# A macaron layer on one core: the score stage in five pieces instead of four, and a reordered end of the first stage

## The chip, the cores and the metric

The kernel runs on one core of a Trainium2 chip, the other cores idle. The metric is device time of one execution in microseconds, the median of several. The engines are named as the profile names them: PE (TensorE matmul), PEld (TensorE weight load), DVE (VectorE), ACT (ScalarE), POOL (GpSimd), SP (SyncE, which issues the DMAs).

## The reference, cut to what matters

```python
def ffn(x):                                   # W_r, W_k, W_v are 256x256
    x_prev = shift x by one token, zeros first
    xr, xk = mu_r*x + (1-mu_r)*x_prev, mu_k*x + (1-mu_k)*x_prev
    return sigmoid(xr @ W_r.T) * (square(relu(xk @ W_k.T)) @ W_v.T)

def attn(x):                                  # 16 heads of 16 columns, 4 batches of 2048 tokens
    q, k, v = split(x @ qkv_w.T + qkv_b)
    q, k = rotary(q), rotary(k)
    p = softmax(q @ k.T * 16**-0.5)
    return (p @ v) @ proj_w.T + proj_b

x = x + 0.5 * ffn(layernorm(x))
x = x + attn(layernorm(x))
x = x + 0.5 * ffn(layernorm(x))               # x is 4 x 2048 x 256, float32
```

## The kernel before

There are three stages. The **first stage** walks over 16 chunks of 512 tokens: normalise, the first feed-forward layer, normalise again, the projections to q, k and v, rotary, and a split of q and k into a high and a low part, all stored to a scratch tensor. From chunk 8 on it also carries row maxima of the first heads (`early_max` on PE, `early_maximum` on DVE), since those need stored keys and queries only. The last chunk is written out by hand (`last_steps`, LAST = 15, one version for each engine). The **attention stage** has 64 heads (16 heads times 4 batches), `HEADCOUNT`, and each head 16 steps `s`, one for each block of 128 keys. The **third stage** is the second feed-forward layer.

One step of the attention stage does this for its 128 keys against all 2048 queries. PE makes the transposed scores (line 1271, contraction 50) in four pieces of 512 queries, here S0 to S3; each piece fills one PSUM bank. ACT takes the exponential of each piece (line 798) into `probs`, which has two buffers in turn. PE multiplies the four quarters of `probs` with the values (line 1298, `add_values`, eight matmul records, here AV); it may start when the last exponential of the step is done. Beside that, PE makes plain scores for a later head (line 1099, `max_pair`, two pairs in a step, 1024 columns each), and DVE reduces each pair to a row maximum (line 900). The maxima become the shift that keeps the exponentials in range.

PSUM has eight banks: four for the pairs (`m_ps`), three for the ring of score pieces (`RING = 3`), one for the sum of AV. `ring_turns` lists every use of the ring in PE's order, turn k takes bank 4 + k % 3, and `bank_free` makes PE wait until the turn three places earlier is done. `lookahead` says how many pieces of the next step are issued within a step: 3. From step 12 of head 62 on (`WIDE_FROM`) there are no more maxima and the ring has seven banks (later five).

PE is in order. Its order in step s, before: AV(s-1), any small product of the previous head (attention transpose at step 4, projection at step 6, shift transpose at step 13), S3(s), pair, S0(s+1), S1(s+1), pair, S2(s+1). By the ring rule S3(s) waits for the exponential of S0(s), and S2(s+1) for that of S3(s). Matmuls with a contraction of 50 or 48 take one or the other half of the array's rows (partitions from 0 or from 64 up), so that two of them can be under way side by side.

Of the kernel before, what the change touches and what calls it, by code (L numbers as in the profile page):

```python
# [26 lines left out]
P = 128  # L27
# [12 lines left out]
STACK = 3 * HD  # L40
# [57 lines left out]
def lookahead(n, s):  # L98

    if n == HEADCOUNT - 1 and s >= OPEN_STEP - 1:  # L100
        return 4
    return 6 if (n, s) >= WIDE_FROM else 3


def ring_turns():

    turns, ends, issued = [("score", 0, 0, j) for j in range(3)], {}, 3
    first = {}
    for n in range(HEADCOUNT):
        for s in range(KB):  # L110
# [3 lines left out]
            end = min(UNITS * n + QC * (s + 1) + lookahead(n, s), UNITS * HEADCOUNT)  # L114
            ends[n, s] = max(end, issued)
            turns += [("score", u // UNITS, u % UNITS // QC, u % QC) for u in range(issued, end)]
# [22 lines left out]
def macaron(nc, x, wqkv_t, bqk, bv2, wp_t, pb, wr_t, wk_t, wv_t, mu, cos, sin, ident, out):  # L139
# [8 lines left out]
    with ctx:  # L148
# [210 lines left out]
        def _(sp):  # L359
# [73 lines left out]
            def step1(c):  # L433
                if 2 <= c < CHUNKS:
                    store_low(c - 2)
# [62 lines left out]
        def _(pool):  # L498
# [28 lines left out]
            def last_low_halves():  # L527
                pool.wait_ge(high_s, 2 * CHUNKS)
                pool.wait_ge(low_s, 2 * LAST)
                for a in range(2):  # L530
                    part = rot_last[:, a, :, :]
# [80 lines left out]
            last_low_halves()  # L612
# [16 lines left out]
        def _(act):  # L629
# [72 lines left out]
            def high_halves(c, a):  # L702
                act.wait_ge(rot_s, 2 * c + 1 + a)
                if c:
                    act.wait_ge(hi_st, HALF_ST * c)
# [73 lines left out]
            def head(n, b, h):  # L779
                for s in range(KB):  # L780
                    if n == 0 and s == 1:
# [4 lines left out]
                    for j in range(QC):  # L786
                        if j == QC - 1:
# [7 lines left out]
                        act.wait_ge(sps, UNITS * n + QC * s + j + 1)  # L795
# [24 lines left out]
        def _(dve):  # L820
# [110 lines left out]
            def rotate(c):  # L931
                if c == 0:
                    dve.wait_ge(w_ld_a, W_LD_A)
                for a in range(2):
# [4 lines left out]
                    if a == 0 and has(c + 2):  # L939
# [27 lines left out]
            def step1(c):  # L967
# [8 lines left out]
                if has(c + 1):  # L976
                    mix_k(f1, c + 1)
                if has(c - 1):
                    rotate(c - 1)
                elif has(c + 1):  # L980
                    mix_r(f1, c + 1)
# [5 lines left out]
            def last_steps():  # L987
# [18 lines left out]
                early_maximum(CHUNKS, 1)  # L1006
                low_halves(LAST - 1)
# [411 lines left out]
```

## Time and profile before

| what | value |
|---|---|
| median of 3 runs | 3406.54 us (3402.99 to 3410.3) |
| the profiled execution, its own time | 3402.01 us |
| its span, first to last instruction | 3399.7 us |
| PE busy | 3342.8 us, 98% |
| DVE busy | 2936.2 us, 86% |
| ACT busy | 2487.9 us, 73% |
| mean granted TensorE clock | 0.996 of 2.4 GHz |

Matmul records hold the time that a pipelined matmul spends in the array, two at a time overlap, and a wait is seen mostly at the weight load in front of the matmul. So a PE that is busy for 98% can still be waiting: the rows on PEld tell.

### The profile page before, as it was taken

How to read it: one execution, taken by the hardware profiler on the slowest of the kernel's cores; microseconds unless marked ns; L12 is line 12 of the kernel's file. 1: busy time of each engine (PE TensorE's matmuls, PEld its weight loads, DVE VectorE, ACT ScalarE, POOL GpSimd, SP SyncE). 2: the span in 40 equal slices, each digit the busy share in tenths (PEclk: the TensorE clock that was granted, in tenths of full speed). 3: DMA queues.
4: the chain of work that ended last, by engine and by line, in shares of the span. 5: the costliest groups of instructions: out<-in, count | busy, mean ns of one | idle time of the engine just before them, and what ended most of it. 6: DMA issues, size and time to landing. Idle time of an engine off the chain costs nothing.

```text
span 3399.7 us, 50344 instructions
## 1 busy us (share of the span) xinstructions
PE 3342.8 (98%) x19008; PEld 1471.6 (43%) x19008; DVE 2936.2 (86%) x3286; ACT 2487.9 (73%) x4825; POOL 556.3 (16%) x603
## 2 busy tenths in 40 slices
PE   8999899999999999999999999999999999999999
PEld 5655533333333333333333333333333333333377
DVE  7888788888888888888888888888888888888587
ACT  5655467777777777777777777777777777777743
POOL 3333311111111111111111111111111111111100
PEclk9999989999999999999999999999999999999999
DMA  5232221111111111111111111111111111110011
GB/s 201 105 131 95 106 91 56 41 39 40 40 40 40 41 41 42 42 42 40 41 42 42 42 42 42 42 42 42 41 40 42 41 40 39 40 40 18 1 50 50
DMA packets 196114, 177.63 MB, mean 52 GB/s; under 512 B 136608, under 2 KB 166560, under 8 KB 183328
## 3 DMA queue, kind: packets, MB, share of 16 engines
q1 hardware_dynamic: 194768, 173.56, 16.0%
q8 instruction: 150, 2.46, 0.3%
q10 hardware_dynamic: 1104, 0.85, 0.1%
q14 instruction: 92, 0.75, 0.1%
HBM read 121.84 MB, written 50.33 MB: 51 GB/s over the span
## 4 chain that ended last, share of the span: by engine, by line
PE 94%; DVE 2%; issue 1%; ACT 1%; POOL 0%; DMA 0%; SPq 0%; ACTq 0%; POOLq 0%; DVEq 0%
PE ps L1271 32%; PE ps L1298 30%; PE ps L1099 16%; PE ps L1076 7%; PE ps L1152 3%; PE ps L1127 2%; PE ps L1311 2%; PE ps L1069 1%; PE ps L1305 1%; DVE mx L900 1%; ACT probs L798 0%; PE ps L1234 0%; DVE gate L889 0%; ACT xn L670 0%; DVE bn L831 0%
## 5 line engine op out<-in xcount | busy, mean ns | idle before, releaser
L900 DVE TENSOR_REDUCE mx<-ps 128x1 f32<-128x1024 f32 x2048 | 2411.4, 1218 | 330.4 <-PE ps L1099 328.0
L798 ACT ACTIVATE probs<-ps 128x512 f32<-128x512 f32 x4096 | 2113.9, 604 | 470.0 <-PE ps L1271 464.2
L1271 PE MATMUL ps<-q_slot,k_slot 50*128 50x512 f32 x4096 | 1497.7, 448 | 2.8 <-issue 1.0
L1099 PE MATMUL ps<-k_slot,q_slot 48*128 48x512 f32 x4096 | 1234.0, 445 | 18.6 <-DVE mx L900 14.2
L1271 PEld LDWEIGHTS ps<-q_slot,k_slot 50*128 50x128 f32 x4096 | 679.3, 185 | 1216.1 <-ACT probs L798 1095.5
L1298 PE MATMUL ps<-probs,vsl 128*32 128x512 f32 x8192 | 1092.7, 605 | 1.1 <-ACT probs L798 0.9
L1099 PEld LDWEIGHTS ps<-k_slot,q_slot 48*128 48x128 f32 x4096 | 516.3, 185 | 92.6 <-issue 33.2
L568 POOL TENSOR_TENSOR rowsum<-oT,minus_one 128x16 f32<-128x16 f32 x64 | 186.5, 2915 | 634.3 <-DVE oT L1027 634.3
L1298 PEld LDWEIGHTS ps<-probs,vsl 128*32 128x32 f32 x8192 | 161.2, 108 | 254.5 <-ACT probs L798 201.1
L585 POOL TENSOR_TENSOR xres<-y_sb,xres 128x256 f32<-128x256 f32 x64 | 47.3, 739 | 764.2 <-ACT y_sb L773 764.2
L560 POOL CAST shift<-negmax 128x16 fp32r<-128x16 f32 x64 | 12.7, 198 | 965.9 <-DVE negmax L907 965.9
L648 ACT ACTIVATE relu<-ps 128x512 f32<-128x512 f32 x64 | 38.3, 598 | 156.1 <-PE ps L1127 156.1
L1076 PE MATMUL ps<-w_v,kact 128*128 128x256 f32 x512 | 119.5, 385 | 2.7 <-ACT kact L655 1.7
L1127 PE MATMUL ps<-xk,w_k 128*128 128x512 f32 x256 | 118.0, 604 | 3.7 <-DVE xk L866 3.7
L1152 PE MATMUL ps<-x2T,w_qkv 128*128 128x512 f32 x240 | 111.7, 610 | 8.6 <-ACT x2T L681 4.8
L512 POOL TENSOR_TENSOR rstd<-veps,minus_half 128x4 f32<-128x4 f32 x48 | 61.2, 1276 | 311.8 <-DVE veps L843 311.8
L524 POOL TENSOR_TENSOR prod<-qkpre,sin_t 128x512 f32<-128x512 f32 x64 | 89.5, 1421 | 113.5 <-ACT qkpre L687 113.5
L1076 PEld LDWEIGHTS ps<-w_v,kact 128*128 128x128 f32 x512 | 97.7, 192 | 18.7 <-issue 2.5
L687 ACT ACTIVATE qkpre<-ps,b_qk 128x512 f32<-128x512 f32 x64 | 44.0, 688 | 75.6 <-PE ps L1152 75.6
L831 DVE BATCH_NORM_STATS2 bn<-xres 128x6 f32<-128x256 f32 x192 | 67.2, 413 | 22.5 <-issue 22.1
L773 ACT ACTIVATE y_sb<-ps 128x256 f32<-128x256 f32 x64 | 24.7, 385 | 74.0 <-PE ps L1311 74.0
L921 DVE SCALAR_TENSOR_TENSOR rot<-ps,b_qk,cos_t 128x512 f32<-128x512 f32 x60 | 43.5, 744 | 39.1 <-ACT qkpre L687 33.7
(70 smaller groups left out, 1599.2 us busy)
## 6 DMA issues: line engine op xcount, KB each, us to landing
q_slot<-qk_scr SPq DMA_DIRECT2D x128, 256.0 KB
k_slot<-qk_scr SPq DMA_DIRECT2D x128, 256.0 KB
qk_scr<-high SPq DMA_DIRECT2D x32, 512.0 KB, 4.8
q_slot<-qk_scr SPq DMA_DIRECT2D x128, 128.0 KB
k_slot<-qk_scr SPq DMA_DIRECT2D x128, 128.0 KB
qk_scr<-rot SPq DMA_DIRECT2D x30, 512.0 KB, 3.0
v_scr<-vout SPq DMA_DIRECT2D x16, 512.0 KB, 3.0
out<-xres SPq DMA_DIRECT2D x16, 512.0 KB, 2.9
```

The costliest lines, as they stand in the source:

```text
L524: last = nc.gpsimd.tensor_tensor(prod[:, a, half, :], qkpre[:, a, 1 - half, :], sin_t[:, span], ALU.mult)
L568: nc.gpsimd.tensor_tensor(rowsum[:, :], oT[:, :, HD], minus_one[:, :], ALU.pow).then_inc(rs_s, 1)
L798: nc.scalar.activation(probs[:, s % 2, j, :], bank(("score", n, s, j)), ACT.Exp, scale=SCALE).then_inc(exps, 1)
L831: last = nc.vector.bn_stats(bn[:, w, t, :], xres[:, CT * c + t, :])
L900: nc.vector.tensor_reduce(mx[:, b % 2, pair // 2, pair % 2:pair % 2 + 1], m_ps[:, k:k + 2, :].rearrange("p a n -> p (a n)"), AX.X, ALU.max ...
L1076: last = nc.tensor.matmul(to[:, t // 2, (t % 2) * DIM:(t % 2 + 1) * DIM], lhsT[:, ko, t * P:(t + 1) * P], w[:, ko, cols], start=ko == 0, s ...
L1099: return nc.tensor.matmul(m_ps[:, kc % 2 if PAIRS * n + u // 2 < EARLY_PAIRS else kc, :], q_slot[n % BATCH][rows, qb * P:(qb + 1) * P].bit ...
L1127: last = nc.tensor.matmul(k_ps[:, mo, :], w_k[:, ko, mo * P:(mo + 1) * P], xk[:, par, ko, :], start=ko == 0, stop=ko == KO - 1)
L1152: last = nc.tensor.matmul(k_ps[:, u % 2, :], w_qkv[:, ko, u * P:(u + 1) * P], transposed_x2(c)[:, ko, :], start=ko == 0, stop=ko == KO - 1)
L1271: nc.tensor.matmul(bank(("score", n, s, j)), k_slot[b][rows, s * P:(s + 1) * P].bitcast(F32R), q_slot[b][rows, j * 512:(j + 1) * 512].bitc ...
L1298: last = nc.tensor.matmul(o_ps[VCOLS * j:VCOLS * (j + 1), :], vsl[:, n % BATCH, s, :], probs[:, s % 2, j, :], start=s == 0, stop=s == KB - 1)
L1311: last = nc.tensor.matmul(to, attnT[:, ko, :], w_p[:, ko, :], start=ko == 0, stop=ko == KO - 1)
```

## The change

Score pieces. `QUERIES = (512, 512, 512, 256, 256)`: each step has five pieces S0 to S4, and five exponentials. The order on PE becomes AV(s-1), small product, S4(s), S0(s+1), pair, S1(s+1), pair, S2(s+1), S3(s+1). `lookahead` becomes 4, the ring stays at three banks. S0 and S2 stand on partitions from 64 up, S1, S3 and S4 on those from 0 up; the second pair swaps its halves (`flip`).

First stage. On DVE the mixing `mix_r` of chunks 9 to 15 stands ahead of `rotate` instead of inside it. On SP the loads of the keys of head 1 stand at the start of step 15 instead of behind `store_low(13)`. The low halves of chunk 14 move from DVE to POOL. Head 1 enters the attention stage with 5 of its pairs done instead of 8 (`AHEAD_FIRST = 10` units), and steps 0 to 2 of head 0 do three pairs each. `add_sines` of chunk 15 moves behind the maxima of steps 0 and 1 of head 0, `high_halves` of chunk 15 from step 1 to step 3.

```diff
+QUERIES = (512, 512, 512, 256, 256)
+PIECES = len(QUERIES)
+PIECE_AT = [sum(QUERIES[:j]) for j in range(PIECES)]
+PIECE_ROWS = (1, 0, 1, 0, 0)
+AHEAD_FIRST = 10
 def max_units(n, step):
+    if n == 0:
+        todo = [(1, u) for u in range(AHEAD_FIRST, UNITS)] + [(2, u) for u in range(AHEAD_UNITS)]
+        begin = 4 * step + 2 * min(step, 3)
+        return todo[begin:begin + (6 if step < 3 else 4)]
 def lookahead(n, s):
-    return 6 if (n, s) >= WIDE_FROM else 3
+    return 6 if (n, s) >= WIDE_FROM else PIECES - 1
...
 # SP, step1
+                if c == LAST:
+                    batch_stored(1)
+                    sp.wait_ge(f1.rps, 2 * LAST)
+                    for half in (0, TILE):
+                        load_keys(0, 1, half)
                 if 2 <= c < CHUNKS:
                     store_low(c - 2)
...
                 if c == LAST:
-                    batch_stored(1)
-                    sp.wait_ge(f1.rps, 2 * LAST)
-                    for half in (0, TILE):
-                        load_keys(0, 1, half)
                     sp.wait_ge(f1.kps, 2 * CHUNKS)
                     for half in (0, TILE):
                         load_queries(0, 1, half)
...
 # POOL, step1
+                if c == CHUNKS:
+                    sine_products(c - 1, 0)
+                    low_halves(c - 2)
+                    sine_products(c - 1, 1)
+                    return
...
 # ACT, head
-                    if n == 0 and s == 1:
+                    if n == 0 and s == 3:
                         high_halves(LAST, 0)
                         high_halves(LAST, 1)
...
-                        nc.scalar.activation(probs[:, s % 2, j, :], bank(("score", n, s, j)), ACT.Exp,
+                        to = probs[:, s % 2, :, :].rearrange("p j n -> p (j n)")[:, PIECE_AT[j]:PIECE_AT[j] + QUERIES[j]]
+                        nc.scalar.activation(to, bank(("score", n, s, j))[:, 0:QUERIES[j]], ACT.Exp,
                                              scale=SCALE).then_inc(exps, 1)
...
 # DVE, rotate and step1
-                    if a == 0 and has(c + 2):
+                    if a == 0 and c + 1 < EARLY_STEP:
                         mix_r(f1, c + 2)
...
-                if has(c + 1):
-                    mix_k(f1, c + 1)
+                mix_k(f1, c + 1)
+                if c == 0 or c >= EARLY_STEP:
+                    mix_r(f1, c + 1)
...
 # DVE, last_steps
-                early_maximum(CHUNKS, 1)
-                low_halves(LAST - 1)
-                early_maximum(CHUNKS, 1)
+                early_maximum(CHUNKS, 2)
                 cosine_product(LAST, 2)
                 cosine_product(LAST, 3)
-                add_sines(LAST, 0)
-                maximum(1, 1, EARLY_PAIRS - PAIRS)
-                add_sines(LAST, 1)
-                for pair in range(EARLY_PAIRS - PAIRS + 1, AHEAD_UNITS // 2):
+                for pair in range(EARLY_PAIRS - PAIRS, AHEAD_FIRST // 2):
                     maximum(1, 1, pair)
...
 # DVE, head
+                    if n == 0 and s < 2:
+                        add_sines(LAST, s)
...
 # PE, score_unit and head
-                rows = slice(TILE * (j % 2), TILE * (j % 2) + FULL)
+                rows = slice(TILE * PIECE_ROWS[j], TILE * PIECE_ROWS[j] + FULL)
...
-                    score_unit(n, s, QC - 1)
+                    score_unit(n, s, PIECES - 1)
+                    next_score(n, s, 0)
                     if units:
                         u, of = units[0][1], n + units[0][0]
                         max_pair(of, u)
-                    next_score(n, s, 0)
                     next_score(n, s, 1)
                     if units:
                         u += 2
-                        max_pair(of, u)
+                        max_pair(of, u, 1)
                     next_score(n, s, 2)
+                    next_score(n, s, 3)
+                    if len(units) > 4:
+                        max_pair(of, u + 2)
```

## Rows read from the trace of the kernel before

**Rows 1.** The page, part 4 (chain that ended last), by engine and line.
```profile
PE 94%; DVE 2%; issue 1%; ACT 1%; POOL 0%; DMA 0%; SPq 0%; ACTq 0%; POOLq 0%; DVEq 0%
```

**Rows 2.** Waits, 700 to 3100 us: who waited for whom, total us, times, longest.
```profile
PEld ps L1271 <- ACT probs L798: 953.9, 1606, 0.8
...
ACT probs L798 <- PE ps L1271: 398.3, 775, 0.6
DVE mx L900 <- PE ps L1099: 270.6, 718, 1.3
```

**Rows 3.** Timeline of ACT, one step: start, duration, instruction, idle before.
```profile
1704.63 2.07 ACT L798 ACTIVATE probs<-ps 128x512 f32<-128x512 f32 x4 [0.54 <-PE ps L1271]
1707.24 0.60 ACT L798 ACTIVATE probs<-ps 128x512 f32<-128x512 f32 x1 [0.54 <-PE ps L1271]
```

**Rows 4.** Timeline of PEld, the same step.
```profile
1705.28 0.18 PEld L1271 LDWEIGHTS ps<-q_slot,k_slot 50*128 50x128 f32 x1 [0.42 <-ACT probs L798]
1705.70 0.16 PEld L1298 LDWEIGHTS ps<-probs,vsl 128*32 128x32 f32 x8 [0.24 <-ACT probs L798]
1706.70 0.18 PEld L1271 LDWEIGHTS ps<-q_slot,k_slot 50*128 50x128 f32 x1 [0.84 <-ACT probs L798]
```

**Rows 5.** Timeline of ACT over steps of head 62, with one small product each.
```profile
3148.51 0.38 ACT L767 ACTIVATE attnT<-ps 128x256 f32<-128x256 f32 x1 [0.49 <-PE ps L1305]
3148.95 2.06 ACT L798 ACTIVATE probs<-ps 128x512 f32<-128x512 f32 x4
...
3155.22 2.06 ACT L798 ACTIVATE probs<-ps 128x512 f32<-128x512 f32 x4
...
3168.26 2.07 ACT L798 ACTIVATE probs<-ps 128x512 f32<-128x512 f32 x4 [0.54 <-PE ps L1271]
```

**Rows 6.** Timeline of ACT with seven banks, where it seldom waits.
```profile
3187.76 0.38 ACT L767 ACTIVATE attnT<-ps 128x256 f32<-128x256 f32 x1
3188.05 4.02 ACT L798 ACTIVATE probs<-ps 128x512 f32<-128x512 f32 x8
3192.94 0.39 ACT L773 ACTIVATE y_sb<-ps 128x256 f32<-128x256 f32 x1 [0.88 <-PE ps L1311]
3193.22 8.43 ACT L798 ACTIVATE probs<-ps 128x512 f32<-128x512 f32 x17
3201.44 1.20 ACT L641 ACTIVATE xnT<-ps 128x512 f32<-128x512 f32 x2
3202.96 9.91 ACT L798 ACTIVATE probs<-ps 128x512 f32<-128x512 f32 x20 [0.33 <-PE ps L1298]
```

**Rows 7.** Timeline of PE in chunk 12: columns halved, and the pair that waits.
```profile
348.03 3.70 PE L1152 MATMUL ps<-x2T,w_qkv 128*128 128x512 f32 x8
353.25 0.50 PE L1099 MATMUL ps<-k_slot,q_slot 48*128 48x512 f32 x2 [1.52 <-DVE mx L900]
353.68 3.72 PE L1076 MATMUL ps<-w_qkv,x2T 128*128 128x256 f32 x16
```

**Rows 8.** Timeline of DVE in the same chunk.
```profile
344.68 1.42 DVE L866 SCALAR_TENSOR_TENSOR xk<-xr_even,mus,xnT 128x512 f32<-128x512 f32 x2
346.78 0.75 DVE L921 SCALAR_TENSOR_TENSOR rot<-ps,b_qk,cos_t 128x512 f32<-128x512 f32 x1 [0.69 <-ACT qkpre L687]
348.43 0.75 DVE L921 SCALAR_TENSOR_TENSOR rot<-ps,b_qk,cos_t 128x512 f32<-128x512 f32 x1 [0.90 <-ACT qkpre L687]
349.10 2.87 DVE L874 SCALAR_TENSOR_TENSOR xr_even<-xr_even,mus,xnT 128x512 f32<-128x512 f32 x2
351.90 1.21 DVE L900 TENSOR_REDUCE mx<-ps 128x1 f32<-128x1024 f32 x1
```

**Rows 9.** Timeline of SP and PE: the loads of head 1 and the pair behind them.
```profile
389.39 1.26 SPq L412 DMA_DIRECT2D vsl<-v_scr  x1
...
399.13 0.69 SPq L400 DMA_DIRECT2D k_slot<-qk_scr  x1
...
403.79 0.62 SPq L397 DMA_DIRECT2D q_slot<-qk_scr  x1
...
424.20 0.49 PE L1099 MATMUL ps<-k_slot,q_slot 48*128 48x512 f32 x2 [3.52 <-issue]
```

**Rows 10.** Timeline of DVE at the entry of the attention stage.
```profile
437.09 0.75 DVE L921 SCALAR_TENSOR_TENSOR xnT<-ps,b_qk,cos_t 128x512 f32<-128x512 f32 x1 [0.75 <-ACT qkpre L687]
...
442.28 0.68 DVE L929 TENSOR_TENSOR xnT<-xnT,prod 128x512 f32<-128x512 f32 x1
442.89 6.87 DVE L900 TENSOR_REDUCE mx<-ps 128x1 f32<-128x1024 f32 x6
451.81 2.36 DVE L900 TENSOR_REDUCE mx<-ps 128x1 f32<-128x1024 f32 x2 [2.06 <-PE ps L1099]
455.88 4.82 DVE L900 TENSOR_REDUCE mx<-ps 128x1 f32<-128x1024 f32 x4 [1.71 <-PE ps L1099]
```

**Rows 11.** Timeline of ACT at the entry of the attention stage.
```profile
446.54 0.60 ACT L798 ACTIVATE probs<-ps 128x512 f32<-128x512 f32 x1 [8.02 <-PE ps L1271]
447.03 1.99 ACT L706 ACTIVATE high<-xnT 128x1024 fp32r<-128x1024 f32 x2
```

More of the change, by code:

```diff
@@ L101, in lookahead @@
         return 4
-    return 6 if (n, s) >= WIDE_FROM else 3
+    return 6 if (n, s) >= WIDE_FROM else PIECES - 1
 def ring_turns():
-    turns, ends, issued = [("score", 0, 0, j) for j in range(3)], {}, 3
+    turns, ends, issued = [("score", 0, 0, j) for j in range(PIECES - 1)], {}, PIECES - 1
     first = {}
@@ L113, in ring_turns @@
                 turns.append((misc_turn(n, s), n, s, None))
-            end = min(UNITS * n + QC * (s + 1) + lookahead(n, s), UNITS * HEADCOUNT)
+            end = min(PIECES * (KB * n + s + 1) + lookahead(n, s), PIECES * KB * HEADCOUNT)
             ends[n, s] = max(end, issued)
-            turns += [("score", u // UNITS, u % UNITS // QC, u % QC) for u in range(issued, end)]
+            turns += [("score", u // PIECES // KB, u // PIECES % KB, u % PIECES) for u in range(issued, end)]
             issued = ends[n, s]
@@ L611, in _ @@
             pool.wait_ge(f1.out, 2 * CHUNKS)
-            last_low_halves()
+            low_halves(LAST)
             head_steps(head)
@@ L703, in high_halves @@
                 act.wait_ge(rot_s, 2 * c + 1 + a)
+                if c == LAST:
+                    act.wait_ge(low_s, 2 * c)
                 if c:
@@ L785, in head @@
                         evacuate_T(f2, 0)
-                    for j in range(QC):
-                        if j == QC - 1:
+                    for j in range(PIECES):
+                        if j == PIECES - 1:
                             misc = misc_turn(n, s)
@@ L1093, in max_pair_free, with max_unit @@
                     pe.wait_ge(mxd, pair - 1)
-            def max_unit(n, u):
+            def max_unit(n, u, flip):
                 qb, kc = u // QC, u % QC
-                rows = slice(TILE * (kc % 2), TILE * (kc % 2) + STACK)
+                rows = slice(TILE * ((kc + flip) % 2), TILE * ((kc + flip) % 2) + STACK)
                 return nc.tensor.matmul(m_ps[:, kc % 2 if PAIRS * n + u // 2 < EARLY_PAIRS else kc, :],
@@ L1269, in score_unit @@
                 bank_free(("score", n, s, j))
-                rows = slice(TILE * (j % 2), TILE * (j % 2) + FULL)
-                nc.tensor.matmul(bank(("score", n, s, j)), k_slot[b][rows, s * P:(s + 1) * P].bitcast(F32R),
-                                 q_slot[b][rows, j * 512:(j + 1) * 512].bitcast(F32R), start=True, stop=True).then_inc(sps, 1)
-            wide_units = iter(range(ENDS[HEADCOUNT - 2, 11], UNITS * HEADCOUNT))
+                rows = slice(TILE * PIECE_ROWS[j], TILE * PIECE_ROWS[j] + FULL)
+                nc.tensor.matmul(bank(("score", n, s, j))[:, 0:QUERIES[j]], k_slot[b][rows, s * P:(s + 1) * P].bitcast(F32R),
+                                 q_slot[b][rows, PIECE_AT[j]:PIECE_AT[j] + QUERIES[j]].bitcast(F32R),
+                                 start=True, stop=True).then_inc(sps, 1)
+            wide_units = iter(range(ENDS[HEADCOUNT - 2, 11], PIECES * KB * HEADCOUNT))
             left = [ENDS[HEADCOUNT - 2, 11]]
@@ L1295, in add_values @@
                         pe.wait_ge(o_read, n)
-                pe.wait_ge(exps, UNITS * n + QC * s + QC)
+                pe.wait_ge(exps, PIECES * (KB * n + s + 1))
                 for j in range(QC):
@@ L1317, in _ @@
             pe.wait_ge(f1.out, 2 * CHUNKS)
-            for j in range(QC - 1):
+            for j in range(PIECES - 1):
                 score_unit(0, 0, j)
@@ L1353, in head @@
                         u += 2
-                        max_pair(of, u)
+                        max_pair(of, u, 1)
                     next_score(n, s, 2)
-            max_pair(1, 2 * (EARLY_PAIRS - PAIRS))
-            for u in range(2 * (EARLY_PAIRS - PAIRS) + 2, AHEAD_UNITS, 2):
+                    next_score(n, s, 3)
+                    if len(units) > 4:
+                        max_pair(of, u + 2)
+            for u in range(2 * (EARLY_PAIRS - PAIRS), AHEAD_FIRST, 2):
                 max_pair(1, u)
```

22 lines of the change are left out of this document (10 added, 12 removed).

## The prediction, made before the changed kernel ran

> **What bounds the kernel now.** I read the views in this order: the chain, the waits, one step engine by engine, then the places of the first stage that the diff touches. The chain that ended last is PE for 94% of the span [rows 1], so at first sight PE is simply full. The waits say otherwise: in the 2400 us from 700 to 3100, PE's weight loads for score pieces waited 953.9 us for exponentials, while ACT waited 398.3 us for score pieces and DVE 270.6 us for pairs [rows 2]. PE and ACT wait for each other, in turn, and nobody is full. That is a ring, and its length is the length of a step.
>
> The ring can be read off one step. ACT starts the exponential of S3(s) at 1704.63 [rows 3]; it takes 0.60 (the lone last row of the same group shows that duration), so it ends at 1705.23. The weight load of S2(s+1), which needs that exponential's bank, starts at 1705.28, the first weight load of AV(s) at 1705.70, that of S3(s+1) at 1706.70 [rows 4], and the exponential of S3(s+1) at 1707.24 [rows 3]. As edges: exponential 0.60, signal 0.05, S2 until AV can begin 0.42, AV 1.00, S3 until its exponential begins 0.54. Sum 2.61, and five undisturbed steps from 3155.22 to 3168.26 give 2.608 each [rows 5]. The ring explains the step with nothing left over. Everything else (the other exponentials, both pairs, DVE's 2.36 us of reductions in a step, as the two of 451.81 [rows 10]) fits inside it.
>
> **The ring after the change.** Three banks and five pieces: S3(s+1) is turn 5(s+1)+3, three turns earlier is S0(s+1). So S3(s+1) waits for the exponential of S0 of its own block, and AV(s), behind it on an in-order PE, waits along, although its own inputs were ready one exponential earlier. Behind AV(s) stands S4(s+1), then S0(s+2). ACT takes the exponential of S4(s+1) and then that of S0(s+2), which releases S3(s+2). One turn of the new ring is: exponential of S4, from its start to that of the next one; exponential of S0, 0.60; signal 0.05; S3 until AV; AV 1.00; S4 until its exponential.
>
> Against the old ring this adds one term and shortens two.
>
> Added: the start-to-start time of a 256-column exponential. No row shows one, but ACT's 256-column copies out of PSUM with an exponential right behind are the same shape: 3187.76 to 3188.05 and 3192.94 to 3193.22, so 0.29 and 0.28 [rows 6]; I take 0.285. Bounds: half of a 512-column exponential, (9.91 - 0.60) / 19 = 0.49 [rows 6], so 0.245, if there is no fixed cost at all; and 0.44, as from 3148.51 to 3148.95 [rows 5], where the next exponential in truth awaits its scores. I stay at 0.285, because it is measured with ACT not waiting.
>
> Shortened: S3 until AV, and S4 until its exponential, each by the time of 256 columns in PE. Eight matmul records of 512 columns take 3.70 and sixteen of 256 columns take 3.72 [rows 7], so 0.45 against 0.23: time goes with columns. These float32 records are two passes; the score matmuls are one pass, so 256 columns are about 0.11. Twice that is 0.22. Bounds: 0 (if only latency counted) and 0.22; the proportion seen speaks for the upper end.
>
> So the step changes by +0.285 - 0.22 = +0.065 us, from 2.61 to about 2.67. Bounds: +0.025 with the cheapest exponential, +0.22 with the dearest.
>
> The Trainium skill, page "ScalarE: Activation LUTs", section "What ACT_TABLE_LOAD costs", prices an ACTIVATE with immediate scale and bias at 186 ns + 0.833 ns per element, with back-to-back ones overlapping by 93 ns. By it, 256 columns would be 0.306 from start to start, the step +0.086, and the whole 21 us longer than my sum; it is a rule against splitting. The trace's 0.38 for a copy of 256 columns [rows 6] lies a little under its 0.399.
>
> What could hide the +0.065? PE has slack in the new step: after S4, all of S0, two pairs, S1 and S2 are four more pairings at about 0.22 (half of the 0.45 above), done some 1.1 after AV, while S3 is released at 0.43 + 0.285 + 0.60 + 0.05 = 1.37. DVE needs 2.36 of 2.67. Neither is late next, so neither pays or gains. What the change was able to remove (ACT's wait of 0.54 in a step [rows 3]) stays: in the 0.05 + 0.31 + 1.00 + 0.43 = 1.79 after the exponential of S0, ACT has S1, S2 and S3, about 0.49 + 0.49 + 0.29 = 1.27, and then stands still for 0.5 again. The small products at steps 4, 6 and 13 lie between AV and the last piece both before and after and cost the same.
>
> Steps in this regime: 62 heads of 16, and 12 of head 62, are 1004; I leave out the first four: 1000 x 0.065 = **+65 us**. In the last 20 steps, with five and seven banks, ACT runs nearly without waits [rows 6], and a step costs 3 x 0.49 + 2 x 0.285 in place of 4 x 0.49, so +0.08: 20 x 0.08 = **+1.6 us**.
>
> **The first stage.** Mixing: in chunk 12 the second pair on PE waits 1.52 for DVE, whose reduction of the first pair stands behind `mix_r`, at 349.10 for 2.87 [rows 7, 8]. Ahead of `rotate` it fills a gap of 0.69 after `xk` ends at 346.10 and pushes the first `rot` back by about 0.8; PE's third projection unit then starts some 0.25 later, and the wait of 1.52 goes. Net 1.25, in the six chunks 9 to 14 that show it: **-7.5 us** (bounds -3, if the pushed `rot` is late all along, and -9).
>
> Keys: PE waits 3.52 for the loads of head 1 until 424.20 [rows 9]; nothing shows as the releaser but loads. Their eight issues run from 399.13 to 403.79, so the last landing is 20 us behind the last issue. Keys can go about 8 us sooner, as SP's issue before them is over at 390.65, queries about 2.9 sooner, since they no longer stand behind four key issues of 0.69. If the last issue counts, 2.9 of the 3.52 goes: **-3 us** (bounds 0, if the stores now behind the keys hold DVE up, and -3.5).
>
> Entry: from the end of the last `rot` at 437.84, DVE does two `add_sines` and pairs 3 to 15 until 460.70, with idle gaps of 2.06 and 1.71 [rows 10]. The same work with no gaps is 13 x 1.18 + 4 x 0.65 = 17.9, so until about 455.8, as steps 0 to 2 become bound by DVE; the two `high_halves`, 1.99 of ACT's time [rows 11], now at step 3, can take a good third of the 4.9 back. **-3 us** (bounds +1, -5). The later `add_sines` let SP load head 2 a few us later, and its pairs are wanted at step 12 of head 0, 30 us on: covered; without that cover it would cost the delay itself, once.
>
> **Sum.** 3402.0 + 65 + 1.6 - 7.5 - 3 - 3 = 3455 for the profiled execution. The median of the runs is 4.5 above that execution, so 3459 on the scale of the median, 1.5% slower.
>
> **The rivals.**
> *Forecast, 0.76:* as above. Its own range on the median's scale: 1000 x 0.03 with all gains of the first stage, 3406.5 + 30 + 1.6 - 17.5 = 3421, to 1000 x 0.1 with few, 3406.5 + 100 + 1.6 - 2 = 3506.
> *Faster, 0.12:* AV does not stand behind all of S3. If AV's weight loads and first products ran under the short S3, that edge would fall from 0.31 to about 0.17 (the weight load of S3 alone is 0.18 [rows 4]), and the step would change by 0.065 - 0.14 = -0.075: 3402 - 75 + 1.6 - 13.5 = 3315. It decides from an edge about 0.05 shorter than mine. Against it: now AV begins 0.42 after S2's weight load, that is behind its weights and its columns. For it: no row shows a short score piece.
> *Nothing to see, 0.07:* the exponential at its lower bound and the first stage at its best: 3402 + 25 + 1.6 - 17.5 = 3411, or 3416 on the median's scale; a little more and it is within 0.2%. That bound is what I take for the limit of a measurement of this kernel.
> *Dear, 0.05:* a short exponential at 0.44: 3402 + 220 + 1.6 - 13.5 = 3610. Against it: the 0.29 and 0.28 [rows 6].
>
> The range leaves out Dear and Faster, 0.17, and reaches from just under the third case, 3404, to the forecast's dear end, 3506. Faster by over 0.2%: 0.12. Within: 0.07. Slower: 0.81.
>
> **What would show it.** Right: groups of five exponentials that start 2.67 apart, ACT still idle for about 0.5 before S4's, and the weight load of a score piece that waits for ACT just ahead of AV; a 256-column exponential of about 0.38. First exponential of head 0 some 10 us sooner; no 1.5 us waits of pairs for DVE in chunks 9 to 14. Wrong: AV that starts before S3's columns are through, a step under 2.6, or DVE without idle time in the steps. The most likely cause of a miss is an edge that no row shows: the short piece ahead of AV, or the short exponential ahead of S0's.

## The result, and the profile after

The changed kernel takes 3435.43 us (median of 4 runs, 3432.15 to 3436.31) against 3404.93 us for the kernel before beside it. The ratio is 1.0084, with an interval of 1.0069 to 1.0099, so it is slower by 0.84%. That is the sign that was forecast, inside the range given, and 24 us under the 3459 predicted. The profiled execution has a span of 3434.2 us and a time of 3436.31 us, 34.3 above that of the kernel before.

The chain that ended last is still mostly PE [rows 1]. ACT has gone from 1% to 3%:

```profile
PE 92%; DVE 3%; ACT 3%; issue 2%; DMA 0%; POOL 0%; SPq 0%; ACTq 0%; DVEq 0%; POOLq 0%
```

The waits of the changed kernel, 700 to 3100 us, answer to [rows 2] (total us, times, longest). PE still waits for exponentials and ACT still waits for scores. Each total is a little smaller and neither is gone:

```profile
PEld ps L1285 <- ACT probs L816: 862.5, 1597, 0.8
...
ACT probs L816 <- PE ps L1285: 370.0, 708, 0.5
DVE mx L918 <- PE ps L1113: 299.0, 707, 1.4
```

One step on ACT, the answer to [rows 3]. The groups have five exponentials now. The first is S4, with 256 columns, and ACT still stands idle for half a microsecond before it. (The first two groups are 2.87 apart, since the small product of the shift stands between them.)

```profile
1705.46 2.13 ACT L816 ACTIVATE probs<-ps 128x256 f32<-128x256 f32 x5 [0.53 <-PE ps L1285]
...
1708.33 2.13 ACT L816 ACTIVATE probs<-ps 128x256 f32<-128x256 f32 x5
1710.98 2.13 ACT L816 ACTIVATE probs<-ps 128x256 f32<-128x256 f32 x5 [0.52 <-PE ps L1285]
```

And the same step on PEld, the answer to [rows 4]. The weight load that waits just ahead of AV is that of S3, and S4 stands behind AV:

```profile
1709.25 0.18 PEld L1285 LDWEIGHTS ps<-q_slot,k_slot 50*128 50x128 f32 x1 [0.30 <-ACT probs L816]
1709.56 0.16 PEld L1313 LDWEIGHTS ps<-probs,vsl 128*32 128x32 f32 x8
1710.56 0.19 PEld L1285 LDWEIGHTS ps<-q_slot,k_slot 50*128 50x128 f32 x2 [0.84 <-ACT probs L816]
...
1711.90 0.18 PEld L1285 LDWEIGHTS ps<-q_slot,k_slot 50*128 50x128 f32 x1 [0.31 <-ACT probs L816]
```

The ring can be walked in these rows. S3 until AV: 1709.25 to 1709.56, 0.31. AV: to 1710.56, 1.00. S4 until its exponential: to 1710.98, 0.42. From there, through the exponentials of S4 and S0 and the signal, to the next S3 at 1711.90: 0.92. Sum 2.65, and the last two groups start 2.65 apart.

For the whole attention stage three starts are enough. ACT of the kernel before, step 3 of head 0 (its other end, 3168.26, stands in [rows 5]):

```profile
458.12 2.07 ACT L798 ACTIVATE probs<-ps 128x512 f32<-128x512 f32 x4 [0.60 <-PE ps L1271]
```

ACT of the changed kernel, the same step, the step behind it, and step 11 of head 62:

```profile
441.72 2.37 ACT L816 ACTIVATE probs<-ps 128x256 f32<-128x256 f32 x5 [0.87 <-PE ps L1285]
445.32 2.13 ACT L816 ACTIVATE probs<-ps 128x256 f32<-128x256 f32 x5 [1.23 <-PE ps L1285]
...
3201.16 2.13 ACT L816 ACTIVATE probs<-ps 128x256 f32<-128x256 f32 x5 [0.53 <-PE ps L1285]
```

The first stage gives 458.12 - 441.72 = 16.4 us. The next 1000 steps take 2759.4 instead of 2710.1, so they cost 49.3. From there to the last exponential another 1.9 is lost, and 0.3 comes back in the tail: -16.4 + 49.3 + 1.9 - 0.3 = +34.5.

Of the 49.3, the undisturbed step explains 44.5: averaged over heads 3 to 59 it is 2.652 us against 2.607. The other 4.8 had not been predicted. About 0.9 of it is the step right behind the first of these starts: 445.32 - 441.72 = 3.60 instead of 2.65, with a granted clock of 0.77 from 442 to 448. The other 3.9 fall at the turn from head 1 to head 2. SP, then PEld of the changed kernel there:

```profile
513.42 1.34 SPq L428 DMA_DIRECT2D q_slot<-shiftT  x2
```

```profile
518.32 0.18 PEld L1285 LDWEIGHTS ps<-q_slot,k_slot 50*128 50x128 f32 x1 [0.84 <-ACT probs L816]
520.35 0.28 PEld L1285 LDWEIGHTS ps<-q_slot,k_slot 50*128 50x128 f32 x1 [1.84 <-issue]
...
522.35 0.20 PEld L1313 LDWEIGHTS ps<-probs,vsl 128*32 128x32 f32 x8 [0.24 <-ACT probs L816]
...
526.26 0.20 PEld L1313 LDWEIGHTS ps<-probs,vsl 128*32 128x32 f32 x8 [0.22 <-issue]
...
530.15 0.16 PEld L1313 LDWEIGHTS ps<-probs,vsl 128*32 128x32 f32 x8 [0.19 <-issue]
```

PE waits 1.84 for the shift rows of head 2, which SP sends into `q_slot` from 513.42 on. Behind that wait the steps are 3.9 us long, with the granted clock at half, as the next fence shows (busy us of each engine, granted clock, DMA share, GB/s):

```profile
510.00:520.00 10.00, 8.70 (x57) 3.64 (x53) 7.88 (x8) 7.08 (x18) 1.11 (x3) 0.99 0.25 60
520.00:530.00 10.00, 9.62 (x42) 5.18 (x42) 6.04 (x6) 5.54 (x12) 4.23 (x3) 0.50 0.12 33
530.00:540.00 10.00, 10.00 (x68) 4.14 (x68) 8.80 (x8) 7.88 (x20) 0.00 (x0) 1.00 0.22 92
```

The kernel before has a wait of 1.41 at the same turn, with the clock at 1.00 behind it:

```profile
534.14 0.21 PEld L1271 LDWEIGHTS ps<-q_slot,k_slot 50*128 50x128 f32 x2 [1.41 <-issue]
```

There the turn costs 1.0 us over undisturbed steps, in the changed kernel 4.9.

In the first stage, PE of the changed kernel in chunk 12 [rows 7] no longer waits for a pair, and DVE has done `mix_r` (line 892) ahead of the first `rot` [rows 8]. First PE, then DVE:

```profile
344.53 3.70 PE L1166 MATMUL ps<-x2T,w_qkv 128*128 128x512 f32 x8 [0.16 <-DVE rot L939]
348.16 0.50 PE L1113 MATMUL ps<-k_slot,q_slot 48*128 48x512 f32 x2
```

```profile
342.40 1.41 DVE L892 SCALAR_TENSOR_TENSOR xr_even<-xr_even,mus,xnT 128x512 f32<-128x512 f32 x2
343.73 0.75 DVE L939 SCALAR_TENSOR_TENSOR rot<-ps,b_qk,cos_t 128x512 f32<-128x512 f32 x1
```

The keys of head 1 are asked for at 385.15, and their first pair has no wait ahead of it [rows 9]. SP, then PE:

```profile
385.15 1.24 SPq L409 DMA_DIRECT2D k_slot<-qk_scr  x1
```

```profile
412.30 0.50 PE L1113 MATMUL ps<-k_slot,q_slot 48*128 48x512 f32 x2
```

### The profile page after: what moved, and what is told of

Its sections match the earlier page's. It is cut to its first block, busy times and chain, and to the rows that moved or that the text cites. A ratio compares the mean times of both kernels' runs of the same rounds, so it can differ in the third digit from the quotient of the medians.

```text
span 3434.2 us, 53417 instructions
## 1 busy us (share of the span) xinstructions
PE 3390.7 (99%) x20032; PEld 1591.1 (46%) x20032; DVE 2927.0 (85%) x3284; ACT 2545.1 (74%) x5849; POOL 556.3 (16%) x605
## 4 chain that ended last, share of the span: by engine, by line
PE 92%; DVE 3%; ACT 3%; issue 2%; DMA 0%; POOL 0%; SPq 0%; ACTq 0%; DVEq 0%; POOLq 0%
PE ps L1285 33%; PE ps L1313 29%; PE ps L1113 14%; PE ps L1090 7%; PE ps L1166 3%; PE ps L1141 2%; PE ps L1326 2%; ACT probs L816 2%; PE ps L1083 1%; PE ps L1320 1%; DVE bn L849 0%; DVE mx L918 0%; PE ps L1248 0%; DVE rot L968 0%; DVE gate L907 0%
## 5 line engine op out<-in xcount | busy, mean ns | idle before, releaser
L816 ACT ACTIVATE probs<-ps 128x512 f32<-128x512 f32 (+1 forms) x5120 | 2180.1, 523 | 443.2 <-PE ps L1285 439.5
L1285 PE MATMUL ps<-q_slot,k_slot 50*128 50x512 f32 (+1 forms) x5120 | 1723.4, 430 | 5.7 <-ACT probs L816 2.4
L1285 PEld LDWEIGHTS ps<-q_slot,k_slot 50*128 50x128 f32 x5120 | 756.3, 184 | 1213.4 <-ACT probs L816 1013.2
L1113 PE MATMUL ps<-k_slot,q_slot 48*128 48x512 f32 x4096 | 925.4, 412 | 1.6 <-DVE mx L918 1.5
L1113 PEld LDWEIGHTS ps<-k_slot,q_slot 48*128 48x128 f32 x4096 | 408.1, 186 | 128.2 <-DVE mx L918 24.2
L1090 PEld LDWEIGHTS ps<-w_v,kact 128*128 128x128 f32 x512 | 96.5, 190 | 18.2 <-issue 2.5
L534 POOL TENSOR_TENSOR prod<-qkpre,sin_t 128x512 f32<-128x512 f32 x64 | 86.4, 1372 | 108.2 <-ACT qkpre L702 108.2
```

The costliest lines, as they stand in the source:

```text
L534: last = nc.gpsimd.tensor_tensor(prod[:, a, half, :], qkpre[:, a, 1 - half, :], sin_t[:, span], ALU.mult)
L816: nc.scalar.activation(to, bank(("score", n, s, j))[:, 0:QUERIES[j]], ACT.Exp, scale=SCALE).then_inc(exps, 1)
L1090: last = nc.tensor.matmul(to[:, t // 2, (t % 2) * DIM:(t % 2 + 1) * DIM], lhsT[:, ko, t * P:(t + 1) * P], w[:, ko, cols], start=ko == 0, s ...
L1113: return nc.tensor.matmul(m_ps[:, kc % 2 if PAIRS * n + u // 2 < EARLY_PAIRS else kc, :], q_slot[n % BATCH][rows, qb * P:(qb + 1) * P].bit ...
L1285: nc.tensor.matmul(bank(("score", n, s, j))[:, 0:QUERIES[j]], k_slot[b][rows, s * P:(s + 1) * P].bitcast(F32R), q_slot[b][rows, PIECE_AT[j ...
```

## The experiments

The theory under test: a step is a ring of PE and ACT, and its length follows from which piece sits at each place of the ring. The first stage is a separate, one-time gain. The rivals: AV is not tied to S3, or five pieces cost by their number, wherever the short ones are.

### The first stage alone

The four pieces of 512 queries and PE's old order in a step are put back, and everything else of the change stays.

```diff
-QUERIES = (512, 512, 512, 256, 256)
+QUERIES = (512, 512, 512, 512)
-PIECE_ROWS = (1, 0, 1, 0, 0)
+PIECE_ROWS = (0, 1, 0, 1)
...
                     score_unit(n, s, PIECES - 1)
-                    next_score(n, s, 0)
                     if units:
                         u, of = units[0][1], n + units[0][0]
                         max_pair(of, u)
+                    next_score(n, s, 0)
                     next_score(n, s, 1)
                     if units:
                         u += 2
-                        max_pair(of, u, 1)
+                        max_pair(of, u)
                     next_score(n, s, 2)
-                    next_score(n, s, 3)
```

> All of the change except the pieces: four pieces of 512 and the old order of PE in a step, the new first stage with five pairs done before head 0 and three pairs in its steps 0 to 2. Ring theory: the step stays at 2.607 us; the whole is shorter by what the entry into the attention stage gained in the changed kernel (the last exponential of step 3 of head 0 begins at 441.7 us there, 458.1 before), so 16 us shorter than before, about 3389 us. Rival, a cost for each piece: the same here, since there are four.

Measured: 3382.69 us against 3402.11, ratio 0.994 (0.9928 to 0.9953). The gain is 19 us, more than expected. The step is 2.606, as in the kernel before, and step 3 of head 0 starts 18.5 us sooner.

### The pieces alone

The order of the first stage is put back: `mix_r`, the key loads, the low halves, the maxima ahead and the `add_sines`.

```diff
-AHEAD_FIRST = 10
...
-                    if a == 0 and c + 1 < EARLY_STEP:
+                    if a == 0 and has(c + 2):
                         mix_r(f1, c + 2)
...
-                    if n == 0 and s == 3:
+                    if n == 0 and s == 1:
```

> Only the five pieces, with the first stage of before. Ring theory: step 2.65 us in place of 2.607, so 1000 x 0.045 and about 2 us for the last twenty steps, 3405 + 47 to 52 = about 3455 us. Rival, a cost for each piece: the same, 2.65; this run only separates the two halves of the change.

Measured: 3451.19 us, ratio 1.0139 (1.0125 to 1.0153), step 2.652. By the two ratios the pieces cost 1.4% and the first stage gives back 0.6%. Their product, 1.0078, is within the interval of the whole change, so no effect of one half on the other shows at that resolution.

### The short piece at another place

Still five pieces, two of them short, but the third is short and the fourth is not. S3, the piece ahead of AV, has 512 queries again.

```diff
-QUERIES = (512, 512, 512, 256, 256)
+QUERIES = (512, 512, 256, 512, 256)
```

> The changed kernel with pieces of 512, 512, 256, 512 and 256 queries: the piece ahead of the value product has 512 columns again, S2 has 256. Same number of pieces, exponentials and columns. Ring theory: only the edge from S3 to the value product grows, from 0.309 to 0.428, so the step goes from 2.65 to 2.77 and the whole to about 3435 + 119 = 3554 us. Rival, a cost for each piece: 2.65 and about 3435 us.

Measured: 3547.4 us, ratio 1.0422 (1.0403 to 1.0441), step 2.765. The number of pieces, their sizes and the work are those of the changed kernel, and only the place moved. On PEld of this kernel the edge from S3 to AV is 0.42 again instead of 0.31:

```profile
1706.79 0.18 PEld L1285 LDWEIGHTS ps<-q_slot,k_slot 50*128 50x128 f32 x1 [0.31 <-ACT probs L816]
1707.21 0.16 PEld L1313 LDWEIGHTS ps<-probs,vsl 128*32 128x32 f32 x8 [0.24 <-issue]
```

The rival that prices pieces by their number falls. So does the one in which AV is not tied to S3: its columns count in full.

### The added exponential alone

The kernel before, with the exponential of S3 done as two instructions of 256 columns. No score piece changes; PE's two waits for exponentials count the added one.

```diff
-                        nc.scalar.activation(probs[:, s % 2, j, :], bank(("score", n, s, j)), ACT.Exp,
-                                             scale=SCALE).then_inc(exps, 1)
+                        for half in ((slice(0, 512),) if j < QC - 1 else (slice(0, 256), slice(256, 512))):
+                            nc.scalar.activation(probs[:, s % 2, j, half], bank(("score", n, s, j))[:, half], ACT.Exp,
+                                                 scale=SCALE).then_inc(exps, 1)
...
-                    pe.wait_ge(exps, UNITS * n + QC * s + j + 1)
+                    pe.wait_ge(exps, (QC + 1) * (KB * n + s) + (j + 1 if j < QC - 1 else QC + 1))
...
-                pe.wait_ge(exps, UNITS * n + QC * s + QC)
+                pe.wait_ge(exps, (QC + 1) * (KB * n + s + 1))
```

> The kernel before with one edit: the exponential of S3 is taken in two halves of 256 columns; score products, order on PE and first stage as before. It measures by itself the one term that the change adds to the ring. Ring theory: in place of one exponential of 0.599 the ring has the start-to-start time of a half, 0.281, and a half's duration, 0.386: the step goes from 2.607 to 2.675 and the whole by 1000 x 0.068 + about 1.6, to about 3472 us. If instead a fifth exponential only filled ACT's idle time of 0.54 in a step, the step and the time would stay at about 3402 us.

Measured: 3463.83 us against 3405.68, ratio 1.0173 (1.0158 to 1.0189), step 2.667. The old ring grows by 0.06, which is 0.28 + 0.38 in place of 0.60. Cutting one exponential in two costs 0.06 on the ring. In the changed kernel the added short exponential costs 0.27, since that of S0 stays long, and the two short score pieces give back 0.23 of it.

### The value product one piece sooner

`lookahead` 3 instead of 4: AV(s) stands behind S2(s+1) rather than behind S3(s+1), and S3 and S4 follow it. The halves of the array that pieces and pairs take are set anew, so that neighbours alternate.

```diff
-PIECE_ROWS = (1, 0, 1, 0, 0)
+PIECE_ROWS = (0, 1, 0, 0, 1)
...
-    return 6 if (n, s) >= WIDE_FROM else PIECES - 1
+    return 6 if (n, s) >= WIDE_FROM else PIECES - 2
...
-                        if j == PIECES - 1:
+                        if j == PIECES - 2:
...
+                    score_unit(n, s, PIECES - 2)
                     score_unit(n, s, PIECES - 1)
                     next_score(n, s, 0)
                     if units:
                         u, of = units[0][1], n + units[0][0]
-                        max_pair(of, u)
+                        max_pair(of, u, 1)
                     next_score(n, s, 1)
                     if units:
                         u += 2
-                        max_pair(of, u, 1)
+                        max_pair(of, u)
                     next_score(n, s, 2)
-                    next_score(n, s, 3)
```

> The changed kernel with three pieces ahead instead of four: S3 and S4 both stand behind the product with the values, which then waits only for the exponential of its own last piece (through S2 of the next step). The rows of the array of pieces and pairs are set so that neighbours alternate. Same five pieces, same exponentials. Ring theory: one turn is exponential of S3 to that of S4 0.281, exponential of S4 0.386, signal 0.05, S2 until the value product 0.43, value product 0.995, S3 until its exponential 0.42, sum 2.56: 0.09 under the changed kernel, 0.045 under before; about 3435 - 90 = 3345 us. Rival, a cost for each piece (one more instruction on ACT, one more product on PE): 2.65 again, about 3435 us.

Measured: 3391.61 us, ratio 0.9964 (0.995 to 0.9978). The undisturbed step is 2.550, as the ring said, but the total missed by 47 us. Five steps of each head are longer by 0.12 to 0.17 (at steps 1, 4, 6, 7 and 14), and the step with the projection takes 3.77. A long step and the next on ACT of this kernel:

```profile
1708.06 2.13 ACT L816 ACTIVATE probs<-ps 128x256 f32<-128x256 f32 x5 [0.43 <-PE ps L1285]
1710.79 2.13 ACT L816 ACTIVATE probs<-ps 128x256 f32<-128x256 f32 x5 [0.60 <-PE ps L1285]
1713.34 2.13 ACT L816 ACTIVATE probs<-ps 128x256 f32<-128x256 f32 x5 [0.43 <-PE ps L1285]
```

The cause lies in PEld and DVE of the same step. The second pair (line 1113, at 1708.70) stands ahead of S2 on PE, and its bank is free only when DVE has reduced the pair two places earlier. DVE runs four reductions without a gap, because the projection had held the pairs up:

```profile
1708.50 0.18 PEld L1285 LDWEIGHTS ps<-q_slot,k_slot 50*128 50x128 f32 x1 [0.44 <-ACT probs L816]
1708.70 0.19 PEld L1113 LDWEIGHTS ps<-k_slot,q_slot 48*128 48x128 f32 x2
1708.81 0.19 PEld L1285 LDWEIGHTS ps<-q_slot,k_slot 50*128 50x128 f32 x1
1709.37 0.16 PEld L1313 LDWEIGHTS ps<-probs,vsl 128*32 128x32 f32 x8 [0.37 <-ACT probs L816]
```

```profile
1706.29 4.62 DVE L918 TENSOR_REDUCE mx<-ps 128x1 f32<-128x1024 f32 x4 [1.81 <-PE ps L1113]
```

So the ring was right, and what was missed is a second ring, PE's pairs with DVE. It has 2.36 us of work in a step of 2.55 and joins the first where a pair that stands between the exponential's release and AV is still waiting for DVE.

### The pairs sooner as well

The same kernel with the first pair one place earlier, ahead of S0. The second pair stays where it was, between S1 and S2 (the expectation speaks of both). The first pair also takes the other half of the array.

```diff
                     score_unit(n, s, PIECES - 1)
-                    next_score(n, s, 0)
                     if units:
                         u, of = units[0][1], n + units[0][0]
-                        max_pair(of, u, 1)
+                        max_pair(of, u)
+                    next_score(n, s, 0)
                     next_score(n, s, 1)
```

> As the run with three pieces ahead, with both pairs one score piece sooner in PE's order: the first pair right behind S3 and S4, the second behind S0 and S1 as before. If the long steps of that run (2.71 and 2.67 where 2.55 is the rule) come from the second pair waiting for DVE in front of S2, then DVE, which gets its first pair 0.2 to 0.3 sooner in each step, is late less often: between all of the loss gone (about 0.7 us a head, 45 us, so about 3347 us) and a third of it (3377 us). If they come from something else, 3391 us again.

Measured: 3336.36 us, ratio 0.9795 (0.9781 to 0.9808), step 2.552 with no longer ones between. The long steps are gone although the second pair still stands ahead of S2. DVE gets the first pair sooner, has freed the bank in time, and takes its reductions two and two. This bears out the reading of the run before, though what the other half of the array does was not tried by itself:

```profile
1706.11 2.35 DVE L918 TENSOR_REDUCE mx<-ps 128x1 f32<-128x1024 f32 x2 [0.40 <-PE ps L1113]
1708.65 2.36 DVE L918 TENSOR_REDUCE mx<-ps 128x1 f32<-128x1024 f32 x2 [0.19 <-PE ps L1113]
```

### The short pieces around the block

One line of the changed kernel: the short pieces are the first and the last. The order and `lookahead` stay.

```diff
-QUERIES = (512, 512, 512, 256, 256)
+QUERIES = (256, 512, 512, 512, 256)
```

> The changed kernel with pieces of 256, 512, 512, 512 and 256 queries and nothing else: the released exponential S0 is now the short one, the piece ahead of the value product has 512 columns. Ring theory: 0.281 + 0.386 + 0.05 + 0.43 + 0.995 + 0.42 = 2.56 for a step, 0.09 under the changed kernel: 3435 - 90 = 3345 us, if pairs do not come into the ring; the second pair stands ahead of S2 and S3, so where DVE is late (after a small product or the transpose of the output), steps of about 2.7 as in the run with three pieces ahead are possible, five a head, which would give back up to 55 us. Rival, a cost for each piece: 2.65, 3435 us.

Measured: 3334.96 us, ratio 0.9794 (0.9781 to 0.9808), step 2.551, 10 us better than expected. Two steps on its ACT:

```profile
1708.38 2.13 ACT L816 ACTIVATE probs<-ps 128x256 f32<-128x256 f32 x5 [0.42 <-PE ps L1285]
1710.94 2.13 ACT L816 ACTIVATE probs<-ps 128x256 f32<-128x256 f32 x5 [0.43 <-PE ps L1285]
1713.49 2.27 ACT L816 ACTIVATE probs<-ps 128x256 f32<-128x256 f32 x5 [0.42 <-PE ps L1285]
```

The ring says why: S3 is long again (0.42 until AV instead of 0.31), but the exponential that frees its bank is the short one of S0 (0.38 instead of 0.60). The ring is 0.28 + 0.38 + 0.05 + 0.42 + 1.00 + 0.42 = 2.55. This version beats the changed kernel by 2.9% and the kernel before by 2.1%.

### The mixing back

The first stage alone, with `mix_r` inside `rotate` again in chunks 9 to 15.

```diff
-                    if a == 0 and c + 1 < EARLY_STEP:
+                    if a == 0 and has(c + 2):
                         mix_r(f1, c + 2)
...
-                if c == 0 or c >= EARLY_STEP:
+                if c == 0:
                     mix_r(f1, c + 1)
```

> The run with the first stage alone, with the mixing of chunks 9 to 15 put back inside the rotation. My step of the prediction: six waits of a pair for DVE, 1.25 us each net, so 7.5 us longer than that run, about 3390 us. If the mixing is hidden anyway, 3383 us.

Measured: 3394.99 us, ratio 0.997 (0.9959 to 0.9982). Four starts of the same feed-forward product, from 300 to 400 us, show the period of a chunk. First the changed kernel, then this one (duration min/median/max, first and last start):

```profile
L1141 PEld LDWEIGHTS ps<-xk,w_k x32: 186/190/190, 304.3 to 386.4; 128*128 128x128 f32 x32
```

```profile
L1141 PEld LDWEIGHTS ps<-xk,w_k x32: 186/190/190, 307.3 to 393.7; 128*128 128x128 f32 x32
```

82.1 against 86.4 over three chunks, so 1.4 us a chunk. In the kernel before it is 306.7 to 393.1, also 86.4. So the new place of `mix_r` is what shortened the chunks.

### The key loads back

The first stage alone, with the loads of the keys behind `store_low(13)` again.

```diff
-                if c == LAST:
-                    batch_stored(1)
-                    sp.wait_ge(f1.rps, 2 * LAST)
-                    for half in (0, TILE):
-                        load_keys(0, 1, half)
...
                 if c == LAST:
+                    batch_stored(1)
+                    sp.wait_ge(f1.rps, 2 * LAST)
+                    for half in (0, TILE):
+                        load_keys(0, 1, half)
                     sp.wait_ge(f1.kps, 2 * CHUNKS)
```

> The new first stage with the old score pieces, but the first keys of head 0 are asked for behind the store of the last lower half again, as in the kernel before; the three pairs of products in head 0 and the new places of the mixing stay. The theory that the early request removes a wait: the wait of 3.5 us ahead of TensorE's first transpose of keys comes back, the granted clock falls behind it, and the time is 3 to 6 us above the new first stage alone (3382.7): 3386 to 3389. The rival, that the request is hidden by the mixing that now ends sooner: 3383, within 1 us. Together with the run that took the mixing back (3395.0) the two parts should add up to the gain of 19.4 us of the first stage, with a rest of 1 to 5 us for the three pairs in head 0 and the clock.

The keys moved here are those of head 1, and what waits for them is the first pair of head 1, not a transpose.

Measured: 3396.41 us (3388.76 to 3401.53, 12 runs), ratio 0.9977 (0.9968 to 0.9986). That is 14 us above the first stage alone, not 3 to 6, and both answers were wrong. On SP the first load of keys is issued at 391.31, 7.8 us sooner than in the kernel before [rows 9]. PE reaches the pair 9.5 us sooner (411.19, against 420.68), so it waits longer:

```profile
391.31 0.69 SPq L409 DMA_DIRECT2D k_slot<-qk_scr  x1
```

```profile
409.31 1.88 PE L1165 MATMUL ps<-relu,w_qkv 128*128 128x512 f32 x4
416.85 0.80 PE L1112 MATMUL ps<-k_slot,q_slot 48*128 48x512 f32 x2 [5.66 <-issue]
```

From that issue to the pair it is 25.5 us, and in the kernel before 25.1 [rows 9]. The data take the same time, so a faster mixing turns into a longer wait unless the request moves too.

The two runs with one part back can be compared at the first exponential of head 0. It starts at 436.95 in the kernel before, 422.26 in the first stage alone, 430.75 with the mixing back and 430.56 with the keys back. So the mixing is worth 8.5 us when the keys are early (430.75 - 422.26), but 6.4 when they are late (436.95 - 430.56): the wait has grown from 3.52 to 5.66, by 2.1. The two parts do not add up, since each is worth more with the other in place.

In the medians the two runs lose 12 and 14 us, more than the 19 that there were to lose. Much of that lies in the heads behind: from step 3 of head 0 on, heads 0 and 1 take 91.8 and 92.0 us in these two kernels, 86.4 in the first stage alone. Part of that is the clock. Three starts on ACT with the keys back:

```profile
447.39 2.08 ACT L815 ACTIVATE probs<-ps 128x512 f32<-128x512 f32 x4 [1.02 <-PE ps L1284]
451.46 2.08 ACT L815 ACTIVATE probs<-ps 128x512 f32<-128x512 f32 x4 [1.99 <-PE ps L1284]
455.52 2.06 ACT L815 ACTIVATE probs<-ps 128x512 f32<-128x512 f32 x4 [1.99 <-PE ps L1284]
```

These steps take 4.07 us, with a granted clock of 0.50 from 450 to 455.

### The shift rows ahead of the loads

The best version, with SP in head 1 storing the shift rows of head 2 ahead of the eight loads of a later head.

```diff
             def head(n, b, h):
+                if n == 1:
+                    store_shift(n + 1, (b + 1) % BATCH)
                 if 1 <= n <= HEADCOUNT - BATCH:
...
-                if n + 1 < HEADCOUNT:
+                if n != 1 and n + 1 < HEADCOUNT:
                     store_shift(n + 1, (b + 1) % BATCH)
```

> The pieces of 256, 512, 512, 512, 256 queries (3335.0), and in head 1 alone SyncE's queue stores and loads back the shift rows of head 2 ahead of the eight loads of a later head instead of behind them. Theory: TensorE's wait of some 2 us for the shift rows at the turn from head 1 to head 2 comes from their place behind those loads; it goes, and with it 2 to 5 us (2 without a fall of the granted clock behind it, up to 5 with one): 3330 to 3333. Rival: the load lands late because it takes some 7 us at that place whatever is ahead of it; then it is early enough all the same if it is issued several us sooner, and the time is the same as above. Second rival: the shift rows are then waited for by the loads, the keys come late one head on, and the time is 2 us or more above 3335.

Measured: 3337.57 us, ratio 0.9809 (0.9794 to 0.9823), no better than 3334.96 (ratio 0.9794, and the intervals overlap). The wait at the turn from head 1 to 2 went: head 1 takes 42.48 instead of 44.94 us. But head 2 takes 46.90 instead of 42.47. The loads behind the moved transfer run later (SP issues the last of those sixteen at 539.25, in place of 525.53), and the shift rows of head 3, which SP sends at 553.41, are waited for. The wait has moved one head on, as PEld of this kernel shows:

```profile
561.55 0.18 PEld L1287 LDWEIGHTS ps<-q_slot,k_slot 50*128 50x128 f32 x1 [3.26 <-issue]
```

That is near the second rival, except that the shift rows of the next head come late and not its keys. In this run, moving one small transfer past the loads only changed who waits; that the loads still under way hold up the later shift rows was not tried by itself.

## Why the prediction was right, and where it was off

**The ring was right.** The step is set by the turn that was named: exponentials of S4 and S0, signal, S3, AV, S4. The other placements follow from the same edges. Ahead of the runs the ring gave 2.77 for the third piece short and 2.675 for the split exponential; the measured steps are 2.765 and 2.667. With the edges as measured it gives 2.55 for the short pieces around, where 2.551 was seen.

**Its size was off: +0.065 predicted, +0.0445 measured.** That is 20 of the 24 us. Of the rest, 5 are the median below, and the first stage and the stalls partly cancel. No term was far out, but two small errors point the same way.

- Until AV: 0.31, as predicted. AV: 1.00, as predicted.
- S4 until its exponential: 0.42 instead of 0.43. The two short pieces give back 0.23 instead of 0.22.
- The two exponentials and the signal: 0.92 instead of the 0.285 + 0.60 + 0.05 = 0.935 of the prediction.

That makes 0.27 - 0.23 = 0.04 for the change of the step, where 0.065 stood. Edges read at two decimals are good to some 0.01, and 1000 steps turn each 0.01 into 10 us. The prediction's own range (0.03 to 0.1) covered that; its middle did not.

The 0.28 can be read off the groups. Five exponentials in 2.13 are the short one's start-to-start time, three of 0.49 and the last one's 0.38: 2.13 - 1.47 - 0.38 = 0.28. The Trainium skill, page "ScalarE: Activation LUTs", section "What ACT_TABLE_LOAD costs", would make it 0.306. The trace does not agree: with that figure the step would be 2.68, an estimate, where 2.652 was measured.

**The wide region:** +1.6 predicted, +1.9 measured.

**The first stage: -13.5 predicted, -16.4 measured** in the changed kernel, -18.5 in the run with the first stage alone. The first exponential of head 0 comes 13.5 us sooner (423.49 against 436.95), where some 10 was forecast.

- Mixing: -7.5 predicted. 1.4 us a chunk over six chunks is 8.5. The waits of 1.52 went, as said.
- Keys: -3 predicted, and the whole wait of 3.52 went. The step that failed here is "if the last issue counts", the queries. With the keys back the queries go 2.9 us later than in the first stage alone (394.04 against 391.13) and the wait is 5.66; had they set it, 2.7 of wait would have been left with the keys early, and none is. What the prediction also missed is that the two edits depend on each other: the wait grows with the mixing sooner.
- Entry: -3 predicted. From the first exponential of head 0 to step 3 it is 441.72 - 423.49 = 18.2 us, before 458.12 - 436.95 = 21.2, so -2.9. The size agrees, in part by luck: DVE was to run without a gap, and five gaps of 0.43 to 0.59 are left from 424 to 441, where there were two of 2.06 and 1.71 [rows 10].
- What is left, 16.4 - 8.5 - 3.5 - 2.9 = 1.5, was not named. The granted clock may hold it: the kernel before has 0.72 from 400 to 406 and, behind the wait that went, from 424 to 430, the changed one 1.00 from 400 to 424. No run separates it.

**Stalls that were not predicted: +4.8.** Of this, 0.9 is the slow step behind step 3 of head 0. The rest is the wait for the shift rows at the turn from head 1 to head 2. In the kernel before it costs 1.0 us; here the granted clock falls behind it, and it costs 4.9, so 3.9 more. Most kernels here have such a wait, but with the pieces alone it is 0.49, and with the short piece third there is none. Why the clock falls in one kernel and not in another stays open.

**The median:** 4.5 above the profiled execution was assumed, from the runs of before; here it is 0.9 below. That is the last 5 us.

**The rivals.** *Faster*, AV not behind all of S3, is excluded: with 512 queries in S3 the edge is 0.42, with 256 it is 0.31. *Dear*, 0.44 for a short exponential, is excluded by 0.28. *Nothing to see* needed 0.245 for a short exponential and a step longer by 0.025; 0.28 and 0.0445 were measured.

## What to carry to other kernels

When two engines wait for each other in turn, write the ring as a sum of edges: which instruction frees the bank that the next one needs, and what an in-order engine puts between. Then choose the piece sizes for the places on the ring; the same five pieces gave 2.55, 2.65 or 2.77 a step by order alone. Before moving work along one ring, look for the second that shares an engine with it (here the pairs with DVE), and before removing a wait, ask which request stands a fixed time ahead of the next one.

## What the runs showed of the hardware

- A wait of some 2 us on PE can cost more than it lasts: with a wait of 1.84, the turn from head 1 to head 2 cost 4.9 us in the changed kernel. At this turn (that from head 2 to head 3 in the last run), the granted clock fell to half, 1.2 GHz, behind waits of 1.84 (the changed kernel), 1.98, 1.77, 3.04 and 3.26 us, but not behind 1.41, 1.58 and 2.39. The length of the wait alone does not decide. At half, a step of the changed kernel takes 3.9 us instead of 2.65, and one of the old pieces 4.07 instead of 2.61.
- The time to land of a 128 KB value load differs by place in one kernel: in the run with the short pieces around it is 14.0 us from 460 to 500, 6.6 from 500 to 530 and 2.9 from 530 to 575. The first is issued behind eight loads of a head, the last with no such load issued in the 30 us ahead of it; no run changes the loads around it alone.
- A score piece of 256 columns saves 0.11 to 0.12 us against one of 512, both on the way to AV and on the way to its exponential: PE's time for these goes with columns, and ACT's does not (0.28 against 0.49 from start to start).
